# Alternating key and relative-position banks in an attention prologue, and computing a third of the queries later

### What is the reference?

```python
qkv = x @ qkv_w.T + qkv_b                      # layer 0 adds a low-rank term to q and v
q, k, v = split into heads                     # 16 images x 12 heads, 196 x 16 each
attn = jnp.einsum('bqd,bkd->bqk', q * scale, k)
rel_h = jnp.einsum('bhwc,hkc->bhwk', r_q, Rh)
rel_w = jnp.einsum('bhwc,wkc->bhwk', r_q, Rw)
attn = attn + rel_h[..., :, None] + rel_w[..., None, :]
out = jnp.einsum('bqk,bkd->bqd', softmax(attn), v)
return out @ proj_w.T + proj_b
```

### Which lines change?

The prologue's jobs are put in another order. Slab 0 of the queries follows the transposes of its images at once; then key banks and rel banks alternate, each rel bank one place behind, and the first two value banks end the list. Slab 1 of the queries leaves the prologue for units 17 to 20 in the first chunk. For the second chunk its transposes move from units 17 to 20 to units 21 to 24, and its slab 1 of the queries from units 36 to 39 to units 65 to 68. The work is the same in sum.

```diff
     for g in range(DUOS + 1):
         for kt in range(2 * (g < DUOS)):
             put(START, "xT", 0, g, kt)
-        for kt in range(2 * (g > 0)):
-            put(START, "k", 0, kt, g - 1)
-    for slab in range(2):
-        for g in range(DUOS):
-            put(START, "q", 0, slab, g)
-    for k in range(2 * len(LINES)):
-        put(START, "rel", 0, k // len(LINES), k % len(LINES))
-    for jj in range(CHUNK):
+        if g > 0:
+            put(START, "q", 0, 0, g - 1)
+    for k in range(2 * len(LINES) + 1):
+        if k < 2 * len(LINES):
+            put(START, "k", 0, k % 2, k // 2)
+        else:
+            put(START, "v", 0, 0, 0)
+        if k > 0:
+            put(START, "rel", 0, (k - 1) // len(LINES), (k - 1) % len(LINES))
+    put(START, "v", 0, 1, 0)
+    for g in range(DUOS):
+        put(17 + g, "q", 0, 1, g)
+    for jj in range(2, CHUNK):
         put(2 * jj + 2, "v", 0, jj, 0)
...
         for k in range(2 * DUOS):
-            put(first + 17 + k // 2, "xT", c, k // 2, k % 2)
+            put(first + 21 + k // 2, "xT", c, k // 2, k % 2)
             put(first + 27 + k, "k", c, k % 2, k // 2)
-            put(first + 32 + k, "q", c, k // DUOS, k % DUOS)
+            put(first + 32 + k if k < DUOS else first + 3 * PER_QUAD + 13 + k, "q", c, k // DUOS, k % DUOS)
```

### What does the profiler show before the change?

One profiled execution on the slowest core, in us unless ns is written; L12 is line 12 of the kernel. 1 busy time (PEld: TensorE's weight loads), 2 busy tenths in 40 slices (PEclk: granted clock), 3 DMA queues, 4 the chain that ended last, 5 costly groups with the idle time before them and its releaser, 6 DMA issues. The chain is left out here.

```text
span 2710.4 us, 56113 instructions
## 1 busy us (share of the span) xinstructions
PE 2291.5 (85%) x21128; PEld 1914.4 (71%) x21129; DVE 1197.0 (44%) x2642; ACT 966.7 (36%) x1610; POOL 394.0 (15%) x315
## 2 busy tenths in 40 slices
PE   5999997799395997999996799991999997789992
PEld 2667766698274995767765799980576766689992
DVE  4655553422453343655654522226465553622223
ACT  1444452243010442444442154430355453133330
POOL 2000000233000002000000134332000000033441
PEclk9799996799695998799995599995699998599996
DMA  3000005111102100000006111112000002411113
GB/s 89 4 8 8 8 8 167 41 39 34 49 0 72 45 14 13 2 8 8 14 2 188 49 39 39 39 35 71 13 8 8 8 9 54 135 34 39 39 39 119
DMA packets 55332, 108.39 MB, mean 40 GB/s; under 512 B 10386, under 2 KB 46440, under 8 KB 53888
## 3 DMA queue, kind: packets, MB, share of 16 engines
q1 hardware_dynamic: 40356, 75.32, 10.1%
q0 software_dynamic: 13920, 28.34, 3.3%
q10 hardware_dynamic: 896, 2.41, 0.3%
HBM read 72.17 MB, written 23.79 MB: 35 GB/s over the span
## 5 line engine op out<-in xcount | busy, mean ns | idle before, releaser
L1087 PE MATMUL pH_f<-xT_f,own_f 96*128 96x128 f32 (+3 forms) x4224 | 514.2, 279 | 2.0 <-DVE xT_f L1156 2.0
L1087 PEld LDWEIGHTS pH_f<-xT_f,own_f 96*128 96x128 f32 (+1 forms) x4224 | 498.9, 195 | 3.6 <-DVE xT_f L1156 3.6
L1096 PE MATMUL pY_f<-w,hT_f 128*128 (+1 forms) x2112 | 374.7, 327 | 3.0 <-DVE y_f L1167 3.0
L489 ACT ACTIVATE pt_a<-E_a 98x784 f32<-98x784 f32 x288 | 237.1, 823 | 381.1 <-PE E_a L653 381.0
L522 DVE TENSOR_REDUCE nm_a<-S_a 98x4 f32<-98x784 f32 x288 | 280.5, 974 | 194.4 <-PE S_a L641 188.9
L1096 PEld LDWEIGHTS pY_f<-w,hT_f 128*128 128x128 f32 (+1 forms) x2112 | 339.2, 186 | 4.5 <-issue 4.2
L1134 ACT ACTIVATE hT_f<-pH_f 128x384 f32<-128x384 f32 (+1 forms) x352 | 167.8, 477 | 469.5 <-PE pH_f L1087 469.5
L641 PE MATMUL S_a<-ka_a,qa_a 64*98 64x196 f32 x2304 | 275.4, 360 | 28.8 <-DVE qa_a L420 15.9
L641 PEld LDWEIGHTS S_a<-ka_a,qa_a 64*98 64x98 f32 x2304 | 176.7, 169 | 106.0 <-issue 66.8
L653 PE MATMUL E_a<-qa_a,ka_a 64*98 64x196 f32 x2304 | 242.7, 329 | 2.1 <-ACT pt_a L489 2.1
L1167 DVE TENSOR_TENSOR y_f<-pY_f,b 128x192 f32<-128x192 f32 (+1 forms) x176 | 63.0, 358 | 395.7 <-PE pY_f L1096 395.7
(11 more groups left out here) (180 smaller groups left out, 2657.5 us busy)
## 6 DMA issues: line engine op xcount, KB each, us to landing
w<-in_L_w_dram SPq DMA_DIRECT2D x6, 4608.0 KB
rows_c<-expert_rows_out SPq DMA_DIRECT2D x40, 294.0 KB
ka_a<-kT_a SPq DMA_DIRECT2D x72, 98.0 KB, 2.9
expert_rows_in<-xn SPq DMA_DIRECT2D x3, 2352.0 KB
rel<-in_L_rel_dram SPq DMA_DIRECT2D x3, 1792.0 KB
w<-in_L_w_dram SPq DMA_DIRECT2D x2, 1728.0 KB
res<-in_x_dram SPq DMA_DIRECT2D x4, 588.0 KB
x_f<-xn SPq DMA_DIRECT2D x32, 73.5 KB
```

The costliest lines, as they stand in the source:

```text
L489: act.activation(pt[:, u % 4], E[:, :, 0:DUO], ACT.Exp).then_inc(s_exp, 1)
L1087: ins = pe.matmul(pH[:, k % 2, g, j * rows:(j + 1) * rows], own[0:kk, k % 2, kt, f:f + P], xT[0:kk, k % 2, kt], start=kt == 0, stop=kt == 1)
L1096: ins = pe.matmul(pY[:, 0:C], hT[:, k % 2, j], w2[:, bass.ds(e * (KF * C) + j * C, C)], start=j == 0, stop=j == KF - 1)
```

### How fast was the old version?

| | before |
|---|---|
| median of the runs | 2697.14 us |
| profiled execution | 2712.36 us |
| its span in the profile | 2710.4 us |
| mean granted TensorE clock | 0.879 |
| PE busy | 2291.5 us (85%) |
| PEld busy | 1914.4 us (71%) |
| DVE busy | 1197.0 us (44%) |
| ACT busy | 966.7 us (36%) |

### Faster or slower?

Slower: a run takes 0.82% more time than it did.

The kernel after takes 2723.79 us (median of 9 runs, 2710.83 to 2732.19); the kernel before, on the same chip, 2698.65 (9 runs, 2695.58 to 2706.83). The ratio is 1.0082, with a 95% interval of 1.0065 to 1.0100. The prediction was 2677 us and faster; the range of 2662 to 2693 does not hold the time.

The account below looks back on a forecast made before the run. TensorE was taken to pace each prologue until the last query bank, then the copies out of the two banks. Terms -5 + 5.5 - 2.6 - 4, about -6 to -7 a layer, three layers about -20: 2677 us, range 2662 to 2693.

Parts of the forecast that it names:

- The prologue gets 5 us shorter: Prologue of each attention: TensorE work ahead of the first scores 77.3 us, with gaps about 79, against 84: minus 5.
- The keys hide under the copies: Prologue: key banks run under the relative-position copies; the key transfer, starting some 4 us before the end, should just be hidden.
- Two value banks leave the first units, minus 2.6 us: First units of each attention: two value banks, 1.3 us each, move into the prologue, saving 2.6 us.
- The alternation keeps the clock up, minus 4 us: Five slow units after the first maxima: a kept-up clock gives back up to 6 us; 4 taken.
- The deferred queries cost what they save, 5.5 us: Four query banks, 1.37 us each: minus 5.5 in the prologue, plus 5.5 in units 17 to 20, where TensorE is full.
- The way to the other side, the clock falling inside the alternation, 2718 us: Prologue alternation: eight key banks cost 2.7 us, not 1.37: +11 a layer against -3 of gain; chance of slower 0.09.

### Why was the prediction wrong?

**The main cause of the slowdown is the place of the four early query banks.** The change puts one query bank (the matmuls of one small job of the prologue, which fill one bank of PSUM) behind each pair of transposes. ScalarE empties query banks as well as transposes, and the second transpose of each of the next two pairs waits 0.50 us for it. With this order TensorE stays at half clock (0.50 granted, 1.2 of its 2.4 GHz) for about 18 us from the first matmul of the second attention, where the kernel before is released after about 8. The whole change, with only these four banks put behind all the transposes, was 0.31% slower instead of 0.82%, and the first row maxima came 3.0 to 4.2 us earlier in each attention. The kernel before, with one query bank behind each pair of transposes and the key banks behind them all, was 0.72% slower (2718.6 against 2700.9 us), and its first maxima came 4 to 5 us later. The deferred queries alone cost 0.33%, and the alternation of key and relative-position banks alone nothing (ratio 1.0000, 0.9982 to 1.0017). The three do not add up exactly; each moves the stretches in which the clock is low.

That the order does it is shown; what in the order holds the clock low is not, as the same edit also changes which matmuls TensorE runs first. In three traces with query banks between the transposes the clock rose 17 to 25 us behind the first matmul in each second and third attention; in four traces without them it rose after about 8 to 11.5 us, all eight times. But the order is not the only thing that decides, and the waits are not needed for a late rise: in the third attention of the first trace of the kernel before, the clock rose 23 us behind the first matmul without any such wait. TensorE was busy for 22.48 of these 22.60 us, at a granted clock of 0.50 (the third number from the end).

```profile
1889.70:1912.30 22.60, 22.48 (x58) 11.83 (x59) 8.06 (x20) 3.94 (x8) 6.67 (x1) 0.50 0.00 0
```

A rival is the transposes themselves: there the rise came 6 us behind the last pair of them (1906.3 to 1912.4), and in the second attention after the change it came 6 us behind them as well (1064.3 to 1070.1). They do not settle it either. With the new order of the prologue alone and no query deferred, TensorE ran query matmuls without a gap for 12 us behind the last transposes of the second attention, still at 0.50:

```profile
1067.00:1079.00 12.00, 12.00 (x20) 4.83 (x19) 0.00 (x0) 4.69 (x9) 0.00 (x0) 0.50 0.00 0
```

The Trainium skill, "TensorE: Matmul & The Clock Gate", section "What's actually happening", says that a clock gate sets TensorE's rate by how busy the engine has been recently. The traces agree in so far as the order of the same jobs moved the rise from about 8 to about 18 us, but the two rows above show TensorE busy almost without a gap at 0.50. The section "A second HAM failure mode: psum-queue depth-cycling" of the same page of the Trainium skill tells of a kernel in which short idle times between groups of matmuls, while banks of PSUM are cycled, make the clock go back and forth between its two levels. Whether the two waits of 0.50 us are of that kind, no run here separates.

The steps of the prediction, one by one (a unit is the scoring of one pair of heads, 96 in an attention; units are counted from the first row maxima):

- **The prologue gets 5 us shorter: failed, by the execution it was read from and by the slow head.** The 84 us to the first scores came from a profiled execution of 2712 us, 14 above the median, in which the clock rose about 23 us behind the first matmul of the first attention. Against it the first maxima do come 8.7 us earlier (77.06 for 85.80). In a trace at the median they come 56.9 us into the second attention and 55.7 after the change: 1.2 us, although four query banks had left the prologue. The forecast took the pace of the transposes and the first banks as given; the new order kept them at half clock for 10 us longer. With the early queries behind the transposes the same attention had its first maxima at 51.5, a gain of 5.4: the term was right in size, for an order that keeps the early rise.
- **The keys hide under the copies: right in place, the transfer not quite hidden.** In the first attention the eight key banks and the relative-position banks alternate at full clock, one key bank every 2.3 to 2.4 us. The key transfer was forecast as just hidden; it started at 71.34 us, and the first scores followed at 76.11, with TensorE idle for 1.07 us behind the last value bank (1.73 us in the second attention). The profile does not name what ended these waits.
- **Two value banks leave the first units, minus 2.6 us: about right.** Units 0 to 4 took 1.7 us less in the second attention (11.8 for 13.5) and 3.0 and 3.1 less in the first and third; the clock is part of these differences.
- **The alternation keeps the clock up, minus 4 us: failed.** In the second attention the clock falls a few microseconds behind the alternation instead of inside the relative-position banks, and stays at 0.50 for the same 27 us. Before, it began 11.5 us ahead of the first maxima and ran partly over banks whose copies take time of their own; now it lies wholly on units. Units 0 to 16 went from 49.3 to 52.3 us, a loss of 2.9 where a gain was forecast. With the alternation alone the second attention shows the same trade: units 0 to 5 took 14.1 us for 17.1, and units 5 to 9 then 13.8 for 9.4.
- **The deferred queries cost what they save, 5.5 us: mis-sized.** Units 16 to 28 of the second attention went from 36.0 to 46.6 us, 10.6 more; with the deferral alone they took 7.8 more. 5.5 of it is the work. The rest is the step of unit 24, where a transpose waits 0.96 us for a relative-position bank to be emptied, and the clock, which falls there (with the deferral alone, scores of 1.63 us for 0.91). The wait alone does not bring it down: in the third attention after the change the same wait stands, the clock stays at 1.00, and units 16 to 28 took 42.2 us, 6.2 more, near the forecast. The second chunk's deferred queries are near neutral: units 28 to 40 gave back 5.3 us and units 64 to 72 took 5.4 more.
- **The way to the other side, the clock falling inside the alternation, 2718 us: the time was near by luck.** (Its terms, 11 us lost and 3 gained a layer, add up to about 2721.) The alternation ran at full clock (in the second attention from 1070 to 1094 us); the low clock lay ahead of it and behind it.

In sum, on average over the three attentions of the two traces: the first maxima came 1.6 us earlier where 5 was forecast, units 0 to 16 took 1.0 us longer where 6.6 less was forecast (2.6 from the value banks and 4 from the clock), and units 16 to 28 took 9.1 more where 5.5 was forecast. With about 1 us less behind them an attention took 7.4 us longer, where 6 to 7 less was forecast. For the second attention alone: 1.2 us saved to the first maxima, 2.9 lost over units 0 to 16, 10.6 over units 16 to 28, 5.3 given back and 5.4 taken again, a little less behind the last unit: 407.3 us for 396.7. The first attention went from 399.9 to 402.4, the third from 396.6 to 405.7, and the two traces stand 24.6 us apart, as the medians do (25.1).

What stays open: what in the order of the first matmuls keeps the clock at half for longer; and why the deferral alone costs 0.33% by its timed runs, when its traced execution was among the fastest of them (2697.74 us, attentions of 397.4 to 397.9 us).

### What carries over to other kernels?

Before a forecast from a prologue at low clock, compare the profiled execution's time with the timed runs, and the same stretch in other stages of the trace: the second attention's 56.8 us beside the first one's 63.2 showed how much of the expected saving hung on one execution. When jobs are interleaved, look for the engine that empties both kinds of bank: two waits of half a microsecond at the start of an attention came with 10 us more at half clock. And the order of the prologue moved the low-clock stretch that follows it without shortening it here (about 27 us in the second attention of both kernels); ask which work that stretch will fall on.

### What did the runs show that was not expected?

- The granted clock of the first attention reads 1.00 from its first matmul, yet the records of 392 columns ran at 0.65 to 0.7 us and later at 0.34. There the pace of the matmuls has to be read and not the column.
- TensorE can be busy without a gap and stay at half clock: 22.48 of 22.60 us at 0.50 in one attention of the kernel before, where another execution of the same kernel was at full clock 8 us behind the first matmul of that attention.
- Three parts of a change, each alone on the kernel before, measured as 0.72%, 0.33% and 0.00% slower; the whole change was 0.82% slower.
